# Reordering the tile sums, copies and one-hots of a graph kernel's edge turns across turns

### What is the reference?

```python
def rel_graph_conv(h, src, dst, etype, coef, bases, loopw, bias):   # layers 0, 1, 2 of the kernel
    hs = h[src]
    c = coef[etype]
    m = c[:, 0:1] * (hs @ bases[0])
    for b in range(1, bases.shape[0]):
        m = m + c[:, b:b + 1] * (hs @ bases[b])
    agg = jax.ops.segment_sum(m, dst, num_segments=h.shape[0])
    return agg + h @ loopw + bias
...
def _rgcn_layer(x, W, SW, b, src, dst, rel):                        # layers 4, 5
    xt = jnp.einsum('nd,rde->rne', x, W)
    msg = xt[rel, src]
    agg = jax.ops.segment_sum(msg, dst, num_segments=x.shape[0])
    return jax.nn.relu(agg + x @ SW + b)
...
agg = jax.ops.segment_sum(x[col] * edge_weight[:, None], row, num_segments=n)   # layer 3, then divided by the degree
agg = jax.ops.segment_sum(x[col], row, num_segments=n)                          # layer 6, then divided by the degree
```

### What was edited?

On TensorE a half's sum now runs ahead of the other half's messages, across turns: the first half of a layer is summed on its own before the turns, and a turn does sum 1, messages 0, sum 0 of the next turn, messages 1. In the last turn the third piece is left out. The four fills of half 0 are placed around sum 1 and messages 0; of the four fills of half 1, two come between the next turn's sum 0 and messages 1, one in the middle of messages 1 and one behind it. ScalarE copies in the same order, and VectorE builds the one-hots of both halves of the next turn one turn ahead. What is computed, and how many instructions do it, stays the same but for the branch on the last turn.

```diff
@@ ScalarE
-                    def evacuate(i, k):
-                        for h in range(2):
-                            evacuate_half(h, k)
+                    def opened(p):
+                        evacuate_half(0, act.snap(count(P, p, r, 0)))
+
+                    def evacuate(i, k, keep=None):
+                        if keep:
+                            keep(0, 0)
+                            keep(0, 1)
+                        evacuate_half(1, k)
+                        if keep:
+                            keep(0, 2)
+                            keep(0, 3)
+                        with act.If(i < TURNS - 1):
+                            evacuate_half(0, act.snap(k + 1))
+                        if keep:
+                            for f in range(4):
+                                keep(1, f)
...
@@ ScalarE, both kinds of layer
-                    edge_passes(act, P, more, r, evacuate)
+                    edge_passes(act, P, more, r, evacuate, opened)
+                    opened(more)
...
@@ TensorE
+                    def sum_half(h, i, k, between=None):
+
+                        gathers_there = pe.snap((i * 3 + 2) // QUAD * 16 + (gathers(RING - 1) * r + 16))
+                        lent_there = pe.snap((k + 1) // QUAD * 16 + 1)
+                        for q in (2 * h, 2 * h + 1):
+                            pe.wait_ge(onehot_ready[q], k + 1)
+                            pe.wait_ge(evacuated[(q + 2) % 4], k + 1)
+                            for t in range(4):
...
+                                last = nc.tensor.matmul(SUM[q % 2][:, t * KEYS:(t + 1) * KEYS], rows_in[:, 4 * q + t, :],
+                                                        onehot[:, 4 * q + t, :], start=True, stop=True)
+                            last.then_inc(summed[q], 1)
+                            if between:
+                                between(q % 2)
+
+                    def mix_half(h, k, between=None):
+
+                        for q in (2 * h, 2 * h + 1):
+                            pe.wait_ge(evacuated[q], k + 1 + h)
+                        pe.wait_ge(added, k * RING + (HALF * h + RING))
+                        for n in range(N_RELS):
+                            if between and n == N_RELS // 2:
+                                between(2)
+                            last = nc.tensor.matmul(MSG[h][:, 0:HALF * WIN], W[:, n, :],
+                                                    sums[:, h, n, :, :].rearrange("p t v -> p (t v)"),
+                                                    start=(n == 0), stop=(n == N_RELS - 1))
+                        last.then_inc(messaged[h], 1)
+                        if between:
+                            between(3)
+
                     def opened(p):
                         pe.wait_ge(pass_opened, P * r + p + 1)
                         apart(pe)
+                        sum_half(0, 0, pe.snap(count(P, p, r, 0)))
+
+                    def messages(i, k, fills=(None, None)):
+
+                        sum_half(1, i, k, fills[0])
+                        mix_half(0, k, fills[0])
+                        with pe.If(i < TURNS - 1):
+                            following = nc.s_assert_within(i + 1, min_val=1, max_val=TURNS - 1,
+                                                           skip_runtime_bounds_check_because="the condition above")
+                            sum_half(0, following, pe.snap(k + 1))
+                        if fills[1]:
+                            for f in range(2):
+                                fills[1](f)
+                        mix_half(1, k, fills[1])
...
@@ VectorE
                     def opened(p):
 
-                        onehots(0, 0, dve.snap(count(P, p, r, 0)))
+                        for h in range(2):
+                            onehots(h, 0, dve.snap(count(P, p, r, 0)))
...
                     def turn(i, k, filling=False):
-                        onehots(1, i, k)
+                        follow(0, i, k)
                         if filling:
                             fill_at(i, 1)
                         adds(0, i, k)
-                        with dve.If(i < TURNS - 1):
-                            following = nc.s_assert_within(i + 1, min_val=1, max_val=TURNS - 1,
-                                                           skip_runtime_bounds_check_because="the condition above")
-                            onehots(0, following, k + 1)
-                            if filling:
-                                fill_at(following, 0)
+                        follow(1, i, k, filling)
                         adds(1, i, k)
```

More of the change, by code:

```diff
@@ L813, in _, with evacuate_half @@
                         keep_lists(0)
-                    def evacuate_half(h, k, between=None):
+                    def evacuate_half(h, k):
                         act.wait_ge(messaged[h], k + 1)
@@ L822, in evacuate_half, with keep @@
                                 ACT.Copy).then_inc(evacuated[q], 1)
-                            if between:
-                                between(q % 2)
-                    def evacuate(i, k):
-                        for h in range(2):
-                            evacuate_half(h, k)
+                    def opened(p):
[13 more added lines that the diff above has]
+                                keep(1, f)
                     def evacuate_filling(i, k):
                         m, part_of = layer["fills"]
[L832 to L837, removed]
+                        halves = [act.snap(i * 2 + (part_of * 2 * TURNS + h)) for h in range(2)]
+                        def keep(h, f):
+                            H = act.snap(halves[h] + (more_slices + 1) * HALVES) if m else halves[h]
+                            keep_fill(m, adjacency[m], H, halves[h], f)
+                        evacuate(i, k, keep)
                 else:
@@ L1091, in _ @@
                         pe.wait_ge(late_weights_in, 48)
+                    def sum_half(h, i, k, between=None):
[5 more added lines that the diff above has]
+                            for t in range(4):
+                                if 4 * q + t < RING - 1:
+                                    pe.wait_ge(gathered[4 * q + t], i * 16 + (GATHER_PASS * r + 16))
+                                else:
+                                    pe.wait_ge(gathered[4 * q + t], gathers_there)
+                                    pe.wait_ge(lent_placed, lent_there)
+                                last = nc.tensor.matmul(SUM[q % 2][:, t * KEYS:(t + 1) * KEYS], rows_in[:, 4 * q + t, :],
[16 more added lines that the diff above has]
+                            between(3)
                     def opened(p):
@@ L1100, in messages_filling @@
                         first = pe.snap(at + (more_slices + 1) * HALVES) if m else at
[L1102 to L1136, removed]
@@ L1137, in _ @@
+                        messages(i, k, [lambda f, h=h: fill(first + h, f, m == 0, h) for h in range(2)])
                 else:
@@ L1521, in opened, with follow @@
                         dve.wait_ge(acc_set, 2 + CHUNKS * (r + 1))
+                    def follow(h, i, k, filling=False):
+                        with dve.If(i < TURNS - 1):
+                            following = nc.s_assert_within(i + 1, min_val=1, max_val=TURNS - 1,
+                                                           skip_runtime_bounds_check_because="the condition above")
+                            onehots(h, following, k + 1)
+                            if filling:
+                                fill_at(following, 0)
                     def turn(i, k, filling=False):
-                        onehots(1, i, k)
+                        follow(0, i, k)
                         if filling:
```

### Where does the old version spend its time?

One profiled execution on the slowest core, in us unless ns is written; L12 is line 12 of the kernel. 1 busy time (PEld: TensorE's weight loads), 2 busy tenths in 40 slices (PEclk: granted clock), 3 DMA queues, 4 the chain that ended last, 5 costly groups with the idle time before them and its releaser, 6 DMA issues.

```text
span 6362.4 us, 134375 instructions
## 1 busy us (share of the span) xinstructions
PE 4953.6 (78%) x26408; PEld 3976.0 (62%) x26409; DVE 3899.9 (61%) x10763; ACT 1579.0 (25%) x3108; POOL 3890.5 (61%) x4125
## 2 busy tenths in 40 slices
PE   6676666887888888877799987777777777776998
PEld 4665565777777677777655546665665666665455
DVE  4322224777777777777766656566665666666766
ACT  1111112333333333333300013333333233333001
POOL 6777777777777677777600017777776777776000
PEclk8777777999999999899899997778888778787999
DMA  3222223555555455555588754444444444444564
GB/s 94 63 67 69 68 69 83 139 138 141 138 139 140 130 136 136 137 137 135 148 283 282 272 161 97 97 98 99 98 98 93 95 95 95 96 96 101 171 188 138
DMA packets 719154, 804.91 MB, mean 127 GB/s; under 512 B 316147, under 2 KB 607471, under 8 KB 718543
## 3 DMA queue, kind: packets, MB, share of 16 engines
q0 software_dynamic: 131872, 271.19, 20.8%
q10 hardware_dynamic: 481717, 270.72, 14.3%
q1 hardware_dynamic: 105210, 259.53, 12.7%
HBM read 529.44 MB, written 277.57 MB: 127 GB/s over the span
## 4 chain that ended last, share of the span: by engine, by line
POOL 50%; issue 22%; PE 20%; DMA 5%; DVE 2%; ACTq 1%; ACT 0%; DVEq 0%; POOLq 0%; SPq 0%
POOL bulk L688 50%; PE sum L1035 7%; DMA bulk<-h_table,srcT_i 4%; PE mixed L1035 3%; PE fill L1035 3%; PE sum L1120 2%; PE mixed L1131 1%; DMA bulk<-in_x_dram,srcT_i 1%; PE lin L977 1%; PE iota_ps L1159 1%; PE agg L1004 0%; PE lin L1160 0%; PE fill L1004 0%; PE lin L1052 0%; ACTq L728 0%
## 5 line engine op out<-in xcount | busy, mean ns | idle before, releaser
L688 POOL DMA_INDIRECT bulk<-h_table,srcT_i x3276 | 3100.7, 946 | 1673.9 <-issue 966.0
L1120 PE MATMUL sum<-bulk 128*128 128x128 f32 x8320 | 1594.8, 320 | 1015.5 <-DMA bulk<-h_table,srcT_i 704.4
L1120 PEld LDWEIGHTS sum<-bulk 128*128 128x128 f32 x8320 | 1282.6, 216 | 1272.0 <-DMA bulk<-h_table,srcT_i 674.5
L1360 DVE TENSOR_TENSOR acc<-mixed,acc 128x16 f32 x4160 | 727.0, 175 | 1749.9 <-PE mixed L1131 1239.0
L819 ACT ACTIVATE bulk<-sum 128x512 f32<-128x512 f32 x1040 | 621.1, 597 | 2222.8 <-PE sum L1120 2050.8
L1131 PE MATMUL mixed<-bulk,mix_w 128*128 128x128 f32 x4992 | 875.6, 338 | 119.0 <-ACT bulk L819 98.4
L688 POOL DMA_INDIRECT bulk<-in_x_dram,srcT_i x819 | 774.7, 946 | 276.5 <-issue 257.2
L1131 PEld LDWEIGHTS mixed<-bulk,mix_w 128*128 128x128 f32 x4992 | 816.5, 247 | 191.4 <-issue 170.2
L1348 DVE TENSOR_TENSOR bulk<-iota_ps,keyT 128x512 f32<-128x512 f32 x1040 | 670.0, 686 | 274.8 <-issue 244.7
L1131 PE MATMUL mixed<-bulk,rel_w 128*128 128x128 f32 x3328 | 685.3, 372 | 137.9 <-ACT bulk L819 137.4
L1131 PEld LDWEIGHTS mixed<-bulk,rel_w 128*128 128x128 f32 x3328 | 610.6, 275 | 198.5 <-issue 185.7
(11 more groups left out here) (235 smaller groups left out, 3831.4 us busy)
## 6 DMA issues: line engine op xcount, KB each, us to landing
adjacency_w<-bulk ACTq DMA_DIRECT2D x416, 392.0 KB
bulk<-adjacency_w SPq DMA_DIRECT2D x147, 896.0 KB, 4.6
lent<-h_table SPq DMA_DIRECT2D x6656, 0.5 KB
adjacency_n<-bulk ACTq DMA_DIRECT2D x416, 196.0 KB
bulk<-adjacency_n SPq DMA_DIRECT2D x147, 448.0 KB, 3.9
bulk<-h_table,srcT_i POOLq DMA_INDIRECT x3276
lent<-in_x_dram SPq DMA_DIRECT2D x1664, 0.5 KB
bulk<-adjacency_w SPq DMA_DIRECT2D x49, 448.0 KB, 4.1
```

The costliest lines, as they stand in the source:

```text
L688: nc.gpsimd.indirect_dma_start(out=rows_in[:, s, :], out_offset=None, in_=rows_of[:, :], in_offset=bass.IndirectOffsetOnAxis(ap=srcT_i[:, ...
L1120: last = nc.tensor.matmul(SUM[q % 2][:, t * KEYS:(t + 1) * KEYS], rows_in[:, 4 * q + t, :], onehot[:, 4 * q + t, :], start=True, stop=True)
L1360: nc.vector.tensor_tensor(acc[:, at], MSG[h][:, s * WIN:(s + 1) * WIN], acc[:, at], ALU.add).then_inc(added, 1)
```

### What were the times without the change?

| | before |
|---|---|
| time, median of 3 | 6361.89 us (6357.13 to 6371.85) |
| profiled execution, its own time and span | 6364.5 us, 6362.4 us |
| TensorE matmul busy | 4953.6 us (78%) |
| VectorE busy | 3899.9 us (61%) |
| GpSimd busy | 3890.5 us (61%) |
| ScalarE busy | 1579.0 us (25%) |
| chain that ended last | GpSimd 50%, issue 22%, TensorE 20%, DMA 5% |
| mean granted TensorE clock | 0.855 |

### What was expected?

GpSimd's gathers were taken to bound the relational layers; +14.5 us at layer ends, less 2.5 and 0.5 at layer starts, gave +11.5 us, 6373 us, 8 times in 10 between 6362 and 6385.

### Did it help?

New time over old: 1.0042, so close to no change.

| | before | after |
|---|---|---|
| median | 6362.7 us (6357.13 to 6371.85, 8 runs) | 6390.63 us (6381.37 to 6394.07, 8 runs) |
| ratio, 95% interval | | 1.0042 [1.0031, 1.0053] |
| profiled execution, span | 6362.4 us | 6387.7 us |
| TensorE matmul, VectorE, GpSimd, ScalarE busy | 4953.6, 3899.9, 3890.5, 1579.0 us | 5006.5, 3898.1, 3890.8, 1570.5 us |
| mean granted TensorE clock | 0.855 | 0.853 |

The kernel became slower by 27.9 us. The direction is the one forecast; the size is 2.4 times the +11.5 us of the sum, and the time lies outside the range.

What follows compares the result with a forecast made beforehand.

Steps and rivals of the forecast that it cites:

- the +11.5 us of the sum: Whole kernel: +14.5 us at the layers' ends, less 2.5 at layer 1's start and 0.5 at the first layer's.
- GpSimd bounds the turns, so the turns win nothing: Relational layers between turns: 832 tiles a layer cost what their gathers cost; TensorE's idle time lies beside the chain, gain nothing.
- The strongest way to a faster kernel: GpSimd's waits on sums: earlier sums free all 54.9 us, less 14.5 at the ends, 6322 us; over 0.2% faster 0.08.
- The layers' starts give back 3 us: GpSimd's wait for the first sum shrinks: about -2.5 us at layer 1, -0.5 at the first layer.
- The ends cost 14.5 us: Behind the last sum, messages 0 and fills add +5 us in layers 1 and 2, +1.5 in 0, 4 and 5.

### Why was the prediction right in direction and wrong in size?

**Main cause.** The loss lies at the ends of the relational layers: from a layer's last gather to what opens the next one it took 73.8 us in four ends before and 108.0 after, +34.2 us, in a kernel that became 27.9 us slower. With sums that run half a turn ahead of messages, the last turn ends with work in a row that used to overlap the last gathers: messages 0, then VectorE's 8 additions (2.3 us), then messages 1, which wait for these additions because both halves' messages share a PSUM bank. From the last sum's end to the end of messages 1 layer 1 took 3.57 us before and 11.66 after, and over the four ends this piece grew by 23.8 of the 34.2 us. Another 8.9 us is that the last sum itself comes later behind the last gather, because the engines enter the last turn late. In layer 1 VectorE is late too: it began the step ahead of its last turn 8 us ahead of the last gather before and 2.8 us behind it after, and messages 0, already done, wait 2.2 us for it; in the other three layers it waits for messages 0. With the old order put back for the last five turns alone the kernel took 6369.18 us beside 6363.41 for the kernel before, a ratio of 1.0008 [0.9999, 1.0017] where the change had 1.0042; the four ends took 76.6 us. The difference between 34.2 and 27.9 is in the main the mean layers, which took 11.7 us less in the profile after, an estimated 7 us of it from a higher granted clock in layer 3.

**GpSimd bounds the turns, so the turns win nothing: right.** TensorE's 235.8 us of waiting for ScalarE's copies vanished, and its waits for gathers grew by 192 us, (817.1 - 704.4) + (283.8 - 204.3). GpSimd's gathers from first to last of the five layers took 2.6 us more in all. (A layer has 819 of them and not 832; the rows of the other 13 tiles come by SyncE's transfers.) The strongest way to a faster kernel, that earlier sums free 54.9 us of GpSimd's waits, did not come about: these waits are 66.5 us after.

**The layers' starts give back 3 us: not shown.** GpSimd's wait for the first sum of layer 1 fell from 3.61 to 2.69 us where -2.5 was forecast, and is 3.50 us in another profile of the changed kernel; that of the first layer fell from 11.97 to 11.74. That is 1.2 us at most.

**The ends cost 14.5 us: the step that failed.** The prediction said that behind the last sum "now stand one more set of messages, 2 x 1.05 us, and up to four more fills of 0.83 us: 5.4 us", and took +5 in each of layers 1 and 2 and +1.5 in each of layers 0, 4 and 5. Measured, for layers 1, 2, 0, 4 and 5: +9.2, +9.0, +0.4, +9.4 and +6.5, together 34.6. It counted TensorE's work at full clock and left out its waits, which stand at nothing in the sum. Messages 1 wait for the additions of messages 0, by a semaphore that stands in the diff; with messages 1 in a bank of their own the ends of layers 1 and 4 were about 3 us shorter. In place of the forecast +5 of layer 1 the trace has +8.1: 3.25 us to the end of messages 0, 2.17 in which they wait for VectorE, 2.31 of additions, and 0.4 by which messages 1 took longer. And it left the last sum where it was, while that came 0.3, 3.8, 2.1 and 2.7 us later in layers 1, 2, 4 and 5. Layer 4 shows best that fills were not the measure: its fills were said to be short and it lost most. There the last sum waited 3.31 us for a gather, and its messages 0 ran at a granted clock of 0.50, 1.97 us for eight matmuls that take 1.08 at full clock.

**What the last turn does alone.** The obvious remedy, messages 0 ahead of the last sum again in the last turn, took 6396.32 us beside 6371.82 for the kernel before, 1.0039 [1.0025, 1.0053], hardly less than the change's loss: in layer 1 VectorE still began its operands 5.7 us behind the last gather and the last sum ended 10.5 us behind it, because the delay comes from the turns before. The opposite, the kernel before with its last turn alone in the new order, took 6399.85 us, 1.0045 [1.0029, 1.0062], with VectorE's operands in time. So there are two ways to a late end, the last turn's order and the lag with which it is entered, each enough for most of the loss (22.1 and 26.9 of the 34.2 us of the ends), and taking away one wins little. Leaving out the sum ahead in turn 50 and giving the last turn the old order took 17.5 of 27.7 us back; only from turn 47 on did the end of layer 1 come back to 17.2 us.

**Why messages 1 wait at all.** The two halves use different columns of one bank. The Trainium skill, PSUM — Partial Sum Buffer, section "PSUM bank collisions raise a hardware error", says that accesses of two engines to one bank at the same moment, even to columns apart, raise an error, and that semaphores should guard the bank rather than the address. No run here shows such a collision; what the runs show is the price of keeping to it where no other work hides the wait, the 3 us an end above.

**The end of layer 0 costs nothing.** It moved by +0.4 us where +1.5 was forecast: GpSimd there still waits for the transfer of the edge rows and does 13 gathers of lists before the next layer's first gather, so the late store is hidden.

**What stays open.** Why the mean layers are faster behind the new order: the granted clock accounts for an estimated 7 us of the 8.0 in layer 3, but what moves it is not shown. How much of each end a cure of one cause alone would give back can't be read from the sum of the pieces, since each hides the other. How many turns short of five would do was not run. The 5.8 us that the last-five-turns kernel has over its kernel before lie within its interval; 4.2 of them stand at its end of layer 4, where a gather landed late and the clock was low, and it has a wait of 6.01 us where it crosses to the old order.

### What carries over to other kernels?

A software pipeline that runs one stage ahead leaves its lag at the end of the loop, and a loop that is followed by a dependent stage pays for it each time: walk the last turn of every engine, instruction by instruction, with every semaphore, before counting what "stands behind" the last input. Look at more than one end: the late engine was VectorE in layer 1 and TensorE in layers 2 and 5. Idle time of an engine that is not the bottleneck is no reason to reorder; here filling 235.8 us of it won nothing and cost 34 us at four ends. If the order is wanted all the same, drain the pipeline some turns before the end (five here), not in the last turn, and if the halves must overlap at the end, give each a bank, which was worth about 3 us an end here.

### What did the runs show of the hardware?

The granted clock of TensorE fell after a short pause. In layer 1's end of the changed kernel TensorE does nothing from 2118.99 to 2121.20; the windows (us; busy of PE, PEld, DVE, ACT, POOL; granted clock; DMA share; GB/s) show full clock in the stretch with the pause, 2.4 GHz, and 0.66 in the 5 us behind it:

```profile
2118.00:2121.00 3.00, 0.99 (x5) 0.63 (x4) 2.08 (x11) 0.60 (x2) 0.00 (x0) 1.00 0.45 142
2121.00:2126.00 5.00, 4.80 (x24) 4.81 (x25) 0.59 (x4) 0.79 (x2) 0.00 (x0) 0.66 0.24 80
```

Within the second stretch, from 2123 to 2125, it is 0.50, the level of 1.2 GHz, and the second eight matmuls of messages 1 took 1.92 us where eight take 1.05 otherwise. With messages 1 in their own bank, where TensorE's pauses are 0.22 and 0.27 us, both sets took 1.05 and the clock was 1.00. Layer 4's end has it again: nothing on TensorE for 3.3 us up to 4833.31, then 0.50 to 4839. What pulled the clock down was not tested by itself.

VectorE's step from a node chunk to the next turn was 1.97 and 2.11 us of idle time that ended on nothing but issue, in two of the altered kernels at the end of layer 1, and 2.09 us in the changed one, where a fill of TensorE ended 0.17 us ahead of it. In the kernel before it was 1.52 us there, ahead of the last gather, where it is hidden; behind it, it can delay the additions.

In two sets of runs the changed kernel had ratios of 1.0042 and 1.0043 while the kernel before took 6362.7 and 6372.97 us, 10.3 us apart, so here the ratios can be compared between sets where the times can't.
